# Recurrence of a Trainium2 kernel: second layer's chunk inputs as full-height matmuls, two source products in place of an added tile

## Chip, cores, metric

The kernel runs on all 8 cores of one Trainium2 chip, one batch row per core, without exchange between cores. The metric is device microseconds of the slowest core; the median of 3 runs is 1015.71 us (1015.68 to 1015.85).

## What is computed

The reference is a chain of four blocks on a 512 x 128 row (a memory filter, six layers of windowed attention with feed-forward, a gated two-layer recurrence, a mixture of experts). The change touches the recurrence alone:

```
def lru_layer(x, Wi, Wif, Whf, bhf, h0):
    ni = tanh(x @ Wi.T);  fi = x @ Wif.T
    def step(h, (ni_t, fi_t)):
        g = sigmoid(h @ Whf.T + bhf + fi_t)
        return h + g * (tanh(ni_t) - h)
for i in range(2):
    h = lru_layer(h, lWi[i], lWif[i], lWhf[i], lbhf[i], l_init_hidden[i])
```

There are 512 steps in each of two layers, and the second layer reads the first one's outputs.

## The kernel before

`stage_recurrence` (from L1271) runs both layers in one loop over steps `s`. Layer 0 is at its step `t = s`, layer 1 at `t = s - LAG`, with `LAG = CH + 5 = 21` and chunks of `CH = 16` steps. All data lies with the 128 features on the partitions. The state is held as `v = h - tn`, where `tn` is the twice-tanh'd candidate of the step, so `h` itself is `v + tn`.

One step of one layer ("cell") is this loop over three engines. PE makes the gate's sum for step t in PSUM (`product`, L1476), four matmuls of 32 output columns each, with weights that were scaled by the last state (`scaled_w`) and with one moving column, the last sigmoid (`kept_part`). ACT takes the sigmoid of that one column (L1689). DVE makes the new state from it with a scan over two columns (L1829), and then scales the 128x128 weights by the new state for PE's step after next (L1783). A step of the loop is two products, two sigmoids, two scans and two scalings, as both layers are under way at once from step 21 to step 511. PE starts the products of step s when ACT has made the sigmoids of step s-1 and DVE the scaled weights for them; it waits for `kept_scaled`, which counts both.

The gate's sum of layer 1 for a whole chunk (`a1`, 16 columns), and its candidate (`ni1`, 16 columns), come from layer 0's outputs of that chunk. Before, DVE adds `v + tn` into a tile `h0` at the last step of a chunk (L1838, phase 15 of the chunk), and counts `h_made`. In the next four steps PE makes, one per step behind the two products of the step: `ni1` from `W_I` and `h0` (phase 0, behind a wait for `h_made`), the part of `a1` from `W_IF` and `h0` (phase 1), the bias (phase 2), and the part from `W_HF` and layer 1's own `tn` (phase 3). Each is a `product` of four 32-column matmuls with 16 moving columns. ACT takes tanh twice of the 16 columns (L1693, L1697) and DVE takes differences of them (`change`, L1793, phase 3).

All matrices are fp32, and the trace shows each fp32 matmul as two passes, each with its own weight load. So a `product` is 8 loads and 8 matmuls; a matmul of full height (128 output columns) is 2 loads and 2 matmuls.

Engines run their own instruction streams in order; the order above is written out by hand. The first layer's inputs are made 128 steps at a time by single full-height matmuls (`early`, with the `Entry` helpers: L154, L167, L184, L202, L1493, L1496, L1499), placed at steps that have a place in `TICK`, which leaves out the phases of the chunk products. SP and POOL do nothing in the loop that it waits for: there are no DMAs in it but loads for the next stage.

Of the kernel before, what the change touches and what calls it, by code (L numbers as in the profile page):

```python
# [8 lines left out]
ALU = mybir.AluOpType  # L9
# [4 lines left out]
NCORES, SEQ, D = 8, 512, 128  # L14
P = 128
# [1255 lines left out]
def stage_recurrence(nc, ins, keep):  # L1271
    CH = 16
    NCH = SEQ // CH
    LAG = CH + 5
    COLS = 32
    UNITS = SEQ // P
    HALF = SEQ // 2
    W_I, W_IF, W_HF = (0, 3), (1, 4), (2, 5)
# [1 line left out]
    EPS = 1e-5  # L1280
    HI, LO = 0, 1

    AT_INPUT, AT_FORGET, AT_BIAS, AT_HIDDEN = 0, 1, 2, 3
    AT_TANH, AT_TANH_TANH, AT_CHANGE, AT_H = 1, 2, 3, CH - 1

    (TOTAL, DEVIATION, SQUARE, COPY, VARIANCE, FLOOR, DIAG, SPREAD, SCALE, SQUARE_X, RMS, RMS_FLOOR_AT, RMS_DIAG, RMS_SPREAD, NORMED,
     CANDIDATE, TANH, TANH_TANH) = 0, 2, 4, 5, 6, 8, 11, 13, 15, 17, 19, 21, 24, 26, 28, 30, 32, 33
    BIAS, FORGET, HIDDEN, CHANGE = 31, 32, 36, 37
    EARLY = 38

    TICK = {s: k for k, s in enumerate(s for s in range(SEQ + LAG) if s % CH not in (AT_INPUT, AT_FORGET, AT_BIAS, AT_HIDDEN))}
    ticks_before = lambda step: sum(s < step for s in TICK)


# [3 lines left out]
    with ExitStack() as ctx:  # L1298
        f = Frame(nc, ctx, "rec")
        x, x0 = keep["x"], keep["x0"]  # L1300
        w, vec = keep["lru_w"], keep["lru_vec"]
        ident, ones, mean = keep["ident"], keep["ones"], keep["mean"]
# [5 lines left out]
        centring, bias, xn, tn = keep["centring"], keep["bias"], keep["xn"], keep["tn"]  # L1308
# [3 lines left out]
        v = [state[n][:, V, :] for n in range(2)]  # L1312
        step_to = [state[n][:, TO, :] for n in range(2)]
        factor = [f.sb(f"factor{n}", [P, 2, SEQ]) for n in range(2)]
        kept_part = [factor[n][:, 1, :] for n in range(2)]
        h0 = f.sb("h0", [P, SEQ])
        scaled_w = [f.sb(f"scaled_w{n}", [P, 2, P]) for n in range(2)]

        hid = f.sb("hid", [P, SEQ])
# [46 lines left out]
        a1 = [f.ps("a1even", [P, BANK]), f.ps("a1odd", [P, BANK])]  # L1366
        ni1 = f.ps("ni1", [P, BANK])
# [11 lines left out]
        ni1_in, ni1_done, tn1_done = f.sem("ni1_in"), f.sem("ni1_done"), f.sem("tn1_done")  # L1379
        tn_done = [keep["tn_done"], tn1_done]  # L1380
        a_in = [f.sem(f"a_in{n}") for n in range(2)]
        delta = [f.sem(f"delta{n}") for n in range(2)]
        h_made = f.sem("h_made")
        a_ps = [f.sem(f"a_ps{n}") for n in range(2)]

        kept_scaled = [f.sem(f"kept_scaled{n}") for n in range(2)]
        v_done = [f.sem(f"v_done{n}") for n in range(2)]
# [29 lines left out]
        def cells(s):  # L1417

            return [(n, s - LAG * n) for n in range(2) if 0 <= s - LAG * n < SEQ]

        def making(s, at):

            r, k = divmod(s, CH)
            return r - 1 if r >= 1 and k == at and r <= NCH else None

        def column(n, t):

            if n == 0:
                return a0[t // P % 2][:, t % P:t % P + 1]
            return a1[t // CH % 2][:, t % CH:t % CH + 1]  # L1430

        def inputs0(u):

            return a0[u % 2][:, 0:P]

        def beside(s, early):

            if s not in TICK:
                return
            for u, at in EARLY_AT.items():  # L1440
                k = TICK[s] - at
                if (BIAS if u == 1 else 0) <= k < EARLY:
                    early(u, k)
# [28 lines left out]
        def _(pe):  # L1472
            def product(out, weights, src, start, stop):

                for m in range(0, P, COLS):
                    last = pe.matmul(out[m:m + COLS, :], weights[:, m:m + COLS], src, start=start, stop=stop, skip_group_check=True)  # L1476
                return last

            def early(u, k):
                if k == DEVIATION:  # L1480
                    entry.pe_deviation(pe, u)
                if k == VARIANCE:
                    entry.pe_variance(pe, 2 * u)
                if k == SPREAD:
                    entry.pe_spread(pe, 2 * u)
                if k == RMS:
                    entry.pe_variance(pe, 2 * u + 1)
                if k == RMS_SPREAD:
                    entry.pe_spread(pe, 2 * u + 1)
                if k == CANDIDATE:  # L1490
                    entry.pe_candidate(pe, u)
                if k == BIAS:
                    pe.matmul(inputs0(u), bias[:, 0, :], ones[:, :], start=True, stop=False, skip_group_check=True)  # L1493
                if k == FORGET:
                    pe.wait_ge(keep["xn_done"], u + 1)
                    pe.matmul(inputs0(u), w[:, W_IF[0], :], unit(xn, u), start=False, stop=False, skip_group_check=True)  # L1496
                if k == HIDDEN:
                    pe.wait_ge(tn_done[0], u + 1)
                    pe.matmul(inputs0(u), w[:, W_HF[0], :], unit(tn[:, 0, :], u), start=False, stop=True, skip_group_check=True).then_inc(a_in[0], 1)  # L1499
# [108 lines left out]
            for k in (BIAS, FORGET, HIDDEN):  # L1608
                early(0, k)
            for s in range(SEQ + LAG):  # L1610
                for n, t in cells(s):

                    if t:
                        pe.wait_ge(kept_scaled[n], 2 * t)
                        product(column(n, t), scaled_w[n][:, (t - 1) % 2, :], kept_part[n][:, t - 1:t], False, True).then_inc(a_ps[n], 1)
                r = making(s, AT_INPUT)
                if r is not None:

                    pe.wait_ge(h_made, r + 1)
                    steps = slice(r * CH, (r + 1) * CH)  # L1620
                    product(ni1[:, steps], w[:, W_I[1], :], h0[:, steps], True, True).then_inc(ni1_in, 1)
                r = making(s, AT_FORGET)
                if r is not None:
                    product(a1[r % 2][:, 0:CH], w[:, W_IF[1], :], h0[:, r * CH:(r + 1) * CH], True, False)
                r = making(s, AT_BIAS)
                if r is not None:
                    product(a1[r % 2][:, 0:CH], bias[:, 1, :], ones[:, 0:CH], False, False)
                r = making(s, AT_HIDDEN)
                if r is not None:

                    pe.wait_ge(tn1_done, r + 1)
                    product(a1[r % 2][:, 0:CH], w[:, W_HF[1], :], tn[:, 1, r * CH:(r + 1) * CH], False, True).then_inc(a_in[1], 1)
                beside(s, early)
            cell(0)
            cell(1)
# [31 lines left out]
        def _(act):  # L1667
# [13 lines left out]

            for s in range(SEQ + LAG):
                for n, t in cells(s):
# [95 lines left out]
        def _(dve):  # L1779
            def scale_weights(n, t):  # L1780

                dve.wait_ge(v_done[n], t + 1)
                dve.tensor_scalar(scaled_w[n][:, t % 2, :], w[:, W_HF[n], :], v[n][:, t:t + 1], None, ALU.mult).then_inc(kept_scaled[n], 1)  # L1783

            def begin(n):

                dve.wait_ge(tn_done[n], 1)
                dve.tensor_tensor(v[n][:, 0:1], tn[:, n, 0:1], tn[:, n, 1:2], ALU.subtract).then_inc(v_done[n], 1)
                scale_weights(n, 0)

            def change(n, first, last):

                return dve.tensor_tensor(step_to[n][:, first:last], tn[:, n, first + 1:last + 1], tn[:, n, first + 2:last + 2], ALU.subtract)  # L1793
# [23 lines left out]
            begin(0)  # L1817
            for s in range(SEQ + LAG):
                for n, t in cells(s):

                    dve.wait_ge(kept_scaled[n], 2 * (t + 1))
                    size = P if n == 0 else CH
                    if t % size == 0:

                        dve.wait_ge(delta[n], t // size + 1)
                    if t % size == size - 1:

                        dve.wait_ge(delta[n], min(t // size + 2, SEQ // size))
                    dve.tensor_tensor_scan(state[n][:, BEFORE:TO, t + 1], factor[n][:, :, t], state[n][:, V:TO + 1, t], 0.0,  # L1829
                                           ALU.mult, ALU.add).then_inc(v_done[n], 1)  # L1830
                for n, t in cells(s):
                    if t + 1 < SEQ:
                        scale_weights(n, t + 1)
                if s % CH == AT_H and s < SEQ:

                    r = s // CH
                    dve.wait_ge(v_done[0], (r + 1) * CH + 1)
                    dve.tensor_tensor(h0[:, r * CH:(r + 1) * CH], v[0][:, r * CH + 1:(r + 1) * CH + 1],  # L1838
                                      tn[:, 0, r * CH + 2:(r + 1) * CH + 2], ALU.add).then_inc(h_made, 1)
                r = making(s, AT_CHANGE)  # L1840
                if r is not None:
                    dve.wait_ge(tn1_done, r + 1)
                    change(1, max(r * CH - 1, 0), SEQ if (r + 1) * CH == SEQ else (r + 1) * CH - 1).then_inc(delta[1], 1)
                    if r == 0:
                        begin(1)
                beside(s, early)

            for b in range(2):
# [280 lines left out]
```

## Time and profile before

| | |
|---|---|
| median of 3 runs | 1015.71 us |
| the profiled execution's own time | 1015.84 us |
| its span on the slowest core (core 2) | 1013.8 us |
| spans of the 8 cores | 1008.3 to 1013.8 us |
| recurrence loop, first to last scan | 617.5 to 954.1 us |
| DVE busy in the whole span | 85% |
| PE busy in the whole span | 83% |

The profile is of one execution. Times are us from the span's start unless marked ns. PE is the matmul row, PEld the weight loads, DVE VectorE, ACT ScalarE. "x8" behind a row is the number of instructions merged in it. A releaser in brackets is what ended the idle time ahead of the row.

### The profile page before, as it was taken

The page shows a single profiled execution, that of the slowest core. Times are in us where ns is not written, and L with a number is a line of the kernel's source. Part 1 is how long each engine was busy: PE and PEld are TensorE (multiplying, and loading weights), DVE is VectorE, ACT ScalarE, POOL GpSimd, SP SyncE. Part 2 cuts the span into 40 slices and gives each one's busy share as a digit, 9 for nine tenths or more (in the row PEclk, how much of TensorE's full clock was granted, in tenths as well). Part 3 has the DMA queues.
Part 4 walks back from the last instruction along what each step waited for, and adds up shares of the span by engine and source line. Part 5 has one row for each costly group of instructions (what it writes and reads, how often), then busy time and mean ns, then how long its engine had stood idle before and what let it go on. Part 6 is the DMA issues. An engine that isn't in the chain of part 4 may idle for free. (4 is left out here: it accounts for less than half of the span.)

```text
span 1013.8 us, 37535 instructions; the slowest of 8 cores (1008.3 to 1013.8 us)
## 1 busy us (share of the span) xinstructions
PE 837.4 (83%) x14665; PEld 666.3 (66%) x14714; DVE 858.1 (85%) x3410; ACT 663.4 (65%) x2474; POOL 441.3 (44%) x366
## 2 busy tenths in 40 slices
PE   7368999998999999999998855788788877787686
PEld 3246777777777777777777744666666666666553
DVE  7277999899899899889988325999999999999775
ACT  1137988998889899899988712554555555555333
POOL 0258878887788877878868202000000000000103
PEclk9679999999999999999999975555555555555589
DMA  4202022010210202112020001000000000000000
GB/s 113 74 11 79 13 65 79 13 56 13 90 56 12 80 12 63 36 61 56 12 76 21 1 1 29 5 4 5 4 4 4 5 4 4 5 4 4 2 1 10
DMA packets 16544, 30.07 MB, mean 30 GB/s; under 512 B 4056, under 2 KB 7408, under 8 KB 16368
## 3 DMA queue, kind: packets, MB, share of 16 engines
q1 hardware_dynamic: 16368, 27.68, 9.5%
q8 instruction: 116, 1.90, 0.8%
q14 instruction: 60, 0.49, 0.2%
HBM read 21.12 MB, written 0.26 MB: 21 GB/s over the span
## 5 line engine op out<-in xcount | busy, mean ns | idle before, releaser
L1783 DVE TENSOR_SCALAR sb_rec_scaled_w<-sb_keep_lru_w,sb_rec_state 128x128 f32<-128x128 f32 x1024 | 246.3, 281 | 1.6
L943 POOL TENSOR_TENSOR sb_lay_rn<-sb_lay_floor,sb_keep_power 128x8 f32<-128x8 f32 x96 | 165.9, 1728 | 76.3 <-DVE sb_lay_floor L1100 72.7
L821 ACT ACTIVATE sb_lay_prob<-ps_lay_bankS,sb_lay_nmax,sb_lay_rn 128x128 f32<-128x128 f32 x384 | 170.6, 473 | 7.7 <-DVE sb_lay_nmax L1118 7.6
L1829 DVE TENSOR_TENSOR_SCAN sb_rec_state<-sb_rec_factor,sb_rec_state 128x2 f32<-128x2 f32 x1024 | 143.6, 160 | 13.6 <-ACT sb_rec_factor L1689 5.7
L564 PE MATMUL ps_lay_bankA<-sb_keep_wqkv,sb_lay_xs 128*128 128x512 f32 x432 | 134.4, 429 | 20.1 <-DVE sb_keep_wqkv L1022 13.2
L951 POOL TENSOR_TENSOR sb_lay_rot<-sb_lay_rot,sb_lay_rotb 128x512 f32<-128x512 f32 x96 | 121.9, 1270 | 11.7 <-DVE sb_lay_rotb L1068 10.7
L1476 PE MATMUL ps_keep_a0even<-sb_rec_factor,sb_rec_scaled_w 128*32 128x1 f32 x2040 | 72.8, 202 | 29.2 <-ACT sb_rec_factor L1689 6.8
L564 PEld LDWEIGHTS ps_lay_bankA<-sb_keep_wqkv,sb_lay_xs 128*128 128x128 f32 x432 | 74.6, 195 | 33.7 <-issue 13.5
L1476 PE MATMUL ps_keep_a0odd<-sb_rec_factor,sb_rec_scaled_w 128*32 128x1 f32 x2048 | 73.0, 202 | 26.0 <-DVE sb_rec_scaled_w L1783 4.8
L1689 ACT ACTIVATE sb_rec_factor<-ps_keep_a0even 128x1 f32<-128x1 f32 x256 | 43.8, 171 | 75.7 <-PE ps_keep_a0even L1476 75.3
L1689 ACT ACTIVATE sb_rec_factor<-ps_keep_a0odd 128x1 f32<-128x1 f32 x256 | 43.8, 171 | 71.2 <-PE ps_keep_a0odd L1476 71.1
L1476 PEld LDWEIGHTS ps_keep_a0even<-sb_rec_factor,sb_rec_scaled_w 128*32 128x32 f32 x2040 | 51.9, 142 | 52.0 <-DVE sb_rec_scaled_w L1783 30.0
L821 ACT ACTIVATION_READ_ACCUMULATOR sb_lay_prob<-ps_lay_bankS,sb_lay_nmax,sb_lay_rn 128x1 f32 x384 | 84.6, 220 | 0.0
L1476 PEld LDWEIGHTS ps_keep_a0odd<-sb_rec_factor,sb_rec_scaled_w 128*32 128x32 f32 x2048 | 52.1, 141 | 48.4 <-DVE sb_rec_scaled_w L1783 33.3
L1759 POOL TENSOR_TENSOR sb_rec_base<-sb_keep_x,sb_keep_xn 128x256 f32<-128x256 f32 x2 | 1.7, 837 | 175.1 <-DVE sb_rec_state L1829 175.1
L1476 PE MATMUL ps_rec_a1odd<-sb_rec_factor,sb_rec_scaled_w 128*32 128x1 f32 x2048 | 72.3, 201 | 4.7 <-ACT sb_rec_factor L1689 4.3
L1093 DVE TENSOR_REDUCE sb_lay_ss<-sb_lay_sq 128x8 f32<-128x512 f32 x96 | 64.9, 676 | 10.5 <-ACT sb_lay_sq L785 10.5
L1476 PE MATMUL ps_rec_a1even<-sb_rec_factor,sb_rec_scaled_w 128*32 128x1 f32 x2040 | 72.2, 201 | 0.8 <-ACT sb_rec_factor L1689 0.5
L1107 DVE TENSOR_REDUCE sb_lay_smax<-ps_lay_bankS 128x8 f32<-128x1024 f32 x48 | 58.5, 1219 | 16.1 <-PE ps_lay_bankS L643 14.4
L176 POOL TENSOR_TENSOR sb_rec_in_rstd<-sb_rec_in_var,sb_keep_power 128x1 f32<-128x1 f32 x4 | 2.2, 550 | 159.9 <-DVE sb_rec_in_var L172 159.9
L785 ACT ACTIVATE sb_lay_sq<-ps_lay_bankA 128x512 f32<-128x512 f32 x96 | 59.9, 626 | 17.7 <-PE ps_lay_bankA L564 15.7
L1068 DVE TENSOR_TENSOR sb_lay_rotb<-ps_lay_bankA,sb_lay_tab 128x256 f32<-128x256 f32 x192 | 71.2, 411 | 0.0
(351 smaller groups left out, 2171.2 us busy)
## 6 DMA issues: line engine op xcount, KB each, us to landing
sb_keep_wraw<-att_wqkv SPq DMA_DIRECT2D x36, 256.0 KB, 5.9
sb_lay_vmix<-sb_lay_vtok SPq DMA_DIRECT2D x48, 128.0 KB, 2.3
sb_lay_wo<-att_wo SPq DMA_DIRECT2D x6, 512.0 KB, 4.6
sb_lay_w<-ffn_w SPq DMA_DIRECT2D x6, 384.0 KB, 4.7
sb_keep_wraw<-moe_w SPq DMA_DIRECT2D x6, 256.0 KB, 4.3
sb_lay_w<-ffn_w SPq DMA_DIRECT2D x6, 192.0 KB, 4.0
sb_lay_scale<-att_scale SPq DMA_DIRECT2D x6, 128.0 KB, 5.2
sb_keep_lru_w<-lru_w SPq DMA_DIRECT2D x1, 576.0 KB, 6.2
```

What stands on the lines that cost most here:

```text
L564: last = pe.matmul(bank[:, :], xs[a][:, i % 2, :], wqkv[c][:, j, :], start=(n == 0), stop=(n == 2))
L785: act.activation(sq[:, j % 2, :], bankA[j % 2][:, :], ACT.Square).then_inc(sq_done, 1)
L821: last = act.activation(prob[:, place, :], bankS[:, q % 2, k * P:(k + 1) * P], ACT.Exp, bias=nmax[:, place:place + 1], scale=rn[:, i % 2, ...
L943: pool.tensor_tensor(rn[:, i % 2, j, :], floor[:, i % 2, j, :], keep["power"][:, 0:1].broadcast_to([P, HB]), ALU.pow).then_inc(rn_done, 1)
L951: pool.tensor_tensor(rot[:, i % 2, j, :], rot[:, i % 2, j, :], rotb[:, j % 2, :], ALU.add).then_inc(added, 1)
L1068: last = dve.tensor_tensor(rotb[:, j % 2, :].rearrange("p (h e) -> p h e", e=DH)[:, :, a:a + H2], part[:, :, c:c + H2], sin, ALU.mult)
L1093: dve.tensor_reduce(ss[:, i % 2, j, :], sq[:, j % 2, :].rearrange("p (h e) -> p h e", e=DH), AX.X, ALU.add).then_inc(ss_done, 1)
L1107: dve.tensor_reduce(smax[:, g * 2 * HQ:(g + 1) * 2 * HQ], bankS[:, :, :].rearrange("p b (h e) -> p (b h) e", e=P), AX.X, ALU.max, negate=T ...
L1476: last = pe.matmul(out[m:m + COLS, :], weights[:, m:m + COLS], src, start=start, stop=stop, skip_group_check=True)
L1689: act.activation(factor[n][:, 1, t:t + 1], column(n, t), ACT.Sigmoid, scale=-1.0).then_inc(kept_scaled[n], 1)
L1783: dve.tensor_scalar(scaled_w[n][:, t % 2, :], w[:, W_HF[n], :], v[n][:, t:t + 1], None, ALU.mult).then_inc(kept_scaled[n], 1)
L1829: dve.tensor_tensor_scan(state[n][:, BEFORE:TO, t + 1], factor[n][:, :, t], state[n][:, V:TO + 1, t], 0.0, ALU.mult, ALU.add).then_inc(v_d ...
```

## The change

The tile `h0`, its add and `h_made` go. What `h0` was multiplied with is multiplied with `v` and with `tn` separately, and PSUM adds the two products. Every chunk product becomes one matmul of full height. There are now six of them in a chunk in place of four products: the bias at phase 15, `W_I` with `tn` at phase 0, `W_I` with `v` at phase 1, `W_IF` with both at phase 2, `W_HF` at phase 4. ACT's tanhs and DVE's `change` move by one step, and `change` ahead of the two scalings of its step; `LAG` becomes 22.

```diff
-    LAG = CH + 5
+    LAG = CH + 6
...
-    AT_INPUT, AT_FORGET, AT_BIAS, AT_HIDDEN = 0, 1, 2, 3
-    AT_TANH, AT_TANH_TANH, AT_CHANGE, AT_H = 1, 2, 3, CH - 1
+    AT_INPUT_TN, AT_INPUT, AT_FORGET, AT_HIDDEN = 0, 1, 2, 4
+    AT_TANH, AT_TANH_TANH, AT_CHANGE = 2, 3, 4
...
-    TICK = {s: k for k, s in enumerate(s for s in range(SEQ + LAG) if s % CH not in (AT_INPUT, AT_FORGET, AT_BIAS, AT_HIDDEN))}
+    TICK = {s: k for k, s in enumerate(s for s in range(SEQ + LAG) if s % CH > AT_HIDDEN)}
...
+        def after(r):
+            return tn[:, 0, r * CH + 2:(r + 1) * CH + 2]
+        def moved(r):
+            return v[0][:, r * CH + 1:(r + 1) * CH + 1]
...
+                if (s + 1) % CH == 0 and s < SEQ:
+                    pe.matmul(a1[s // CH % 2][:, 0:CH], bias[:, 1, :], ones[:, 0:CH], start=True, stop=False, skip_group_check=True)
+                r = making(s, AT_INPUT_TN)
+                if r is not None:
+                    pe.wait_ge(tn_done[0], min(r * CH // P + 2, UNITS) if (r + 1) * CH % P == 0 else r * CH // P + 1)
+                    pe.matmul(ni1[:, r * CH:(r + 1) * CH], w[:, W_I[1], :], after(r), start=True, stop=False, skip_group_check=True)
                 r = making(s, AT_INPUT)
                 if r is not None:
-                    pe.wait_ge(h_made, r + 1)
-                    steps = slice(r * CH, (r + 1) * CH)
-                    product(ni1[:, steps], w[:, W_I[1], :], h0[:, steps], True, True).then_inc(ni1_in, 1)
+                    pe.wait_ge(v_done[0], (r + 1) * CH + 1)
+                    pe.matmul(ni1[:, r * CH:(r + 1) * CH], w[:, W_I[1], :], moved(r), start=False, stop=True, skip_group_check=True).then_inc(ni1_in, 1)
                 r = making(s, AT_FORGET)
                 if r is not None:
-                    product(a1[r % 2][:, 0:CH], w[:, W_IF[1], :], h0[:, r * CH:(r + 1) * CH], True, False)
-                r = making(s, AT_BIAS)
-                if r is not None:
-                    product(a1[r % 2][:, 0:CH], bias[:, 1, :], ones[:, 0:CH], False, False)
+                    for src in (after(r), moved(r)):
+                        pe.matmul(a1[r % 2][:, 0:CH], w[:, W_IF[1], :], src, start=False, stop=False, skip_group_check=True)
                 r = making(s, AT_HIDDEN)
                 if r is not None:
                     pe.wait_ge(tn1_done, r + 1)
-                    product(a1[r % 2][:, 0:CH], w[:, W_HF[1], :], tn[:, 1, r * CH:(r + 1) * CH], False, True).then_inc(a_in[1], 1)
+                    pe.matmul(a1[r % 2][:, 0:CH], w[:, W_HF[1], :], tn[:, 1, r * CH:(r + 1) * CH], start=False, stop=True,
+                              skip_group_check=True).then_inc(a_in[1], 1)
...
-                for n, t in cells(s):
-                    if t + 1 < SEQ:
-                        scale_weights(n, t + 1)
-                if s % CH == AT_H and s < SEQ:
-                    r = s // CH
-                    dve.wait_ge(v_done[0], (r + 1) * CH + 1)
-                    dve.tensor_tensor(h0[:, r * CH:(r + 1) * CH], v[0][:, r * CH + 1:(r + 1) * CH + 1],
-                                      tn[:, 0, r * CH + 2:(r + 1) * CH + 2], ALU.add).then_inc(h_made, 1)
                 r = making(s, AT_CHANGE)
                 if r is not None:
                     dve.wait_ge(tn1_done, r + 1)
                     change(1, max(r * CH - 1, 0), SEQ if (r + 1) * CH == SEQ else (r + 1) * CH - 1).then_inc(delta[1], 1)
-                    if r == 0:
-                        begin(1)
+                for n, t in cells(s):
+                    if t + 1 < SEQ:
+                        scale_weights(n, t + 1)
+                if s == CH + AT_CHANGE:
+                    begin(1)
```

## Rows read from the trace of the kernel before

**Rows 1.** The page: span, and the granted TensorE clock in 40 slices.
```profile
span 1013.8 us, 37535 instructions; the slowest of 8 cores (1008.3 to 1013.8 us)
...
PEclk9679999999999999999999975555555555555589
```

**Rows 2.** Busy time by stretch: us and instructions per engine, granted clock, DMA.
```profile
640.00:660.00 20.00, 15.82 (x582) 12.92 (x577) 19.66 (x134) 11.10 (x70) 0.00 (x0) 0.50 0.02 5
...
955.00:958.00 3.00, 3.00 (x8) 2.37 (x8) 1.39 (x3) 1.27 (x3) 2.29 (x4) 0.50 0.00 0
958.60:961.60 3.00, 1.56 (x9) 1.06 (x7) 1.32 (x4) 1.44 (x4) 0.00 (x0) 1.00 0.00 0
```

**Rows 3.** Timeline of DVE, two chunk ends: start, us, engine, line, tiles.
```profile
833.40 0.17 DVE L1838 TENSOR_TENSOR sb_rec_h<-sb_rec_state,sb_keep_tn 128x16 f32<-128x16 f32 x1
...
842.11 0.28 DVE L1829 TENSOR_TENSOR_SCAN sb_rec_state<-sb_rec_factor,sb_rec_state 128x2 f32<-128x2 f32 x2
...
842.70 0.28 DVE L1829 TENSOR_TENSOR_SCAN sb_rec_state<-sb_rec_factor,sb_rec_state 128x2 f32<-128x2 f32 x2
...
843.28 0.17 DVE L1838 TENSOR_TENSOR sb_rec_h<-sb_rec_state,sb_keep_tn 128x16 f32<-128x16 f32 x1
```

**Rows 4.** The chain of work that ended last, from 842 to 845 us.
```profile
843.37 0.09 DVE sb_rec_h L1838
...
843.51 0.31 PE ps_rec_ni L1476 x7
...
844.18 0.26 DVE sb_rec_state L1829 x2
```

**Rows 5.** Timeline of weight loads, a step with a 16-column product in it.
```profile
844.20 0.20 PEld L1476 LDWEIGHTS ps_keep_a0even<-sb_rec_factor,sb_rec_scaled_w 128*32 128x32 f32 x8 [0.18 <-ACT sb_rec_factor L1689]
...
844.39 0.23 PEld L1476 LDWEIGHTS ps_rec_a1odd<-sb_keep_ones,sb_keep_bias 128*32 128x32 f32 x8
844.78 0.20 PEld L1476 LDWEIGHTS ps_keep_a0even<-sb_rec_factor,sb_rec_scaled_w 128*32 128x32 f32 x8 [0.16 <-ACT sb_rec_factor L1689]
```

**Rows 6.** Timeline of weight loads, a step with a full-height matmul of one column.
```profile
681.28 0.20 PEld L1476 LDWEIGHTS ps_keep_a0even<-sb_rec_factor,sb_rec_scaled_w 128*32 128x32 f32 x8 [0.19 <-DVE sb_rec_scaled_w L1783]
681.48 0.20 PEld L1476 LDWEIGHTS ps_rec_a1odd<-sb_rec_factor,sb_rec_scaled_w 128*32 128x32 f32 x8
681.69 0.50 PEld L167 LDWEIGHTS ps_rec_norm<-sb_keep_mean,sb_rec_in_sq 128*128 128x128 f32 x2
682.21 0.20 PEld L1476 LDWEIGHTS ps_keep_a0even<-sb_rec_factor,sb_rec_scaled_w 128*32 128x32 f32 x8
```

**Rows 7.** Timeline of DVE, the two steps around that matmul.
```profile
681.93 0.28 DVE L1829 TENSOR_TENSOR_SCAN sb_rec_state<-sb_rec_factor,sb_rec_state 128x2 f32<-128x2 f32 x2
...
682.76 0.27 DVE L1829 TENSOR_TENSOR_SCAN sb_rec_state<-sb_rec_factor,sb_rec_state 128x2 f32<-128x2 f32 x2 [0.16 <-ACT sb_rec_factor L1689]
```

**Rows 8.** Timeline of weight loads, a full-height matmul of 128 columns between late products.
```profile
703.77 0.20 PEld L1476 LDWEIGHTS ps_keep_a0odd<-sb_rec_factor,sb_rec_scaled_w 128*32 128x32 f32 x8 [0.22 <-issue]
...
704.09 0.50 PEld L1493 LDWEIGHTS ps_keep_a0even<-sb_keep_ones,sb_keep_bias 128*128 128x128 f32 x2
704.82 0.20 PEld L1476 LDWEIGHTS ps_keep_a0odd<-sb_rec_factor,sb_rec_scaled_w 128*32 128x32 f32 x8 [0.22 <-DVE sb_rec_scaled_w L1783]
```

**Rows 9.** Timeline of weight loads: two full-height matmuls of 8 columns, back to back.
```profile
965.57 0.93 PEld L1529 LDWEIGHTS ps_keep_a0odd<-sb_rec_gate,sb_keep_x 128*128 128x128 f32 x4
```

**Rows 10.** Timeline of weight loads while only layer 0 runs.
```profile
620.74 0.20 PEld L1476 LDWEIGHTS ps_keep_a0even<-sb_rec_factor,sb_rec_scaled_w 128*32 128x32 f32 x8 [0.22 <-issue]
620.96 0.50 PEld L1496 LDWEIGHTS ps_keep_a0odd<-sb_keep_xn,sb_keep_lru_w 128*128 128x128 f32 x2
621.68 0.20 PEld L1476 LDWEIGHTS ps_keep_a0even<-sb_rec_factor,sb_rec_scaled_w 128*32 128x32 f32 x8 [0.22 <-issue]
622.26 0.20 PEld L1476 LDWEIGHTS ps_keep_a0even<-sb_rec_factor,sb_rec_scaled_w 128*32 128x32 f32 x8 [0.38 <-ACT sb_rec_factor L1689]
622.84 0.20 PEld L1476 LDWEIGHTS ps_keep_a0even<-sb_rec_factor,sb_rec_scaled_w 128*32 128x32 f32 x8 [0.38 <-ACT sb_rec_factor L1689]
```

More of the change, by code:

```diff
@@ L1315, in stage_recurrence @@
         kept_part = [factor[n][:, 1, :] for n in range(2)]
-        h0 = f.sb("h0", [P, SEQ])
         scaled_w = [f.sb(f"scaled_w{n}", [P, 2, P]) for n in range(2)]
@@ L1382, in stage_recurrence @@
         delta = [f.sem(f"delta{n}") for n in range(2)]
-        h_made = f.sem("h_made")
         a_ps = [f.sem(f"a_ps{n}") for n in range(2)]
```

## Prediction

> **What bounds the kernel now.** I read the page first, for where the clock stands and how long the span is: 1013.8 us, and from the slice in which the recurrence begins the granted clock is about half [rows 1]. The recurrence, from 617.5 to 954.1 us, is a third of the span and holds the whole change, so I took its busy time by stretch next: in 20 us DVE works 19.66, PE 15.82, at a clock of 0.50, which is the 1.2 GHz level [rows 2]. DVE is full, but that is no proof that PE has room, as the two take turns in one loop. So I went to the timeline. Ordinary steps begin 0.59 us apart (842.11 to 842.70), and a chunk of 16 steps takes 9.88 us (from one add of h0 at 833.40 to the next at 843.28) [rows 3]. 16 x 0.59 is 9.44, so all the work per chunk that the change touches costs 0.44 us of the path now. The chain of waits shows where most of it sits: DVE's add of h0, PE's candidate product that waited for it, and the next scan late at 844.18 [rows 4].
>
> The reader is to see one thing more. The other chunk products of before cost no time: with the bias product between them the loads of two successive steps begin at 844.20 and 844.78, 0.58 apart [rows 5]. Four narrow matmuls slip in behind the step's own narrow ones.
>
> **What a full-height matmul costs in this loop.** The kernel before has such matmuls in the loop already, from the entry of the next 128 steps. One with a single moving column (L167) begins to load at 681.69, as the loads of the second cell's product, begun at 681.48, end 0.20 later; the next step's product begins at 682.21, so PE is held for 0.52 [rows 6]. On DVE the step becomes 0.83 (681.93 to 682.76), and the scan waited for ACT's sigmoid, which reads PE's sum [rows 7]. That is 0.24 over 0.59. One with 128 moving columns holds PE for 0.73 (704.09 to 704.82); there the step's products were late already and ran as fast as they can, 0.32 for both (703.77 to 704.09), and the whole step took 1.05 [rows 8].
>
> No full-height matmul with 16 moving columns is in the loop of before. It lies between 0.52 (1 column) and 0.73 (128 columns). I take 0.54: on a straight line 15/127 of the 0.21 between them is 0.025, and it is far nearer to the first. A step with one in it then takes 0.32 + 0.54 = 0.86, or 0.27 over 0.59. After one step of waiting the products no longer wait for anything but PE, so steps in a row cost this each time; 1.05 for 128 columns was such a step.
>
> The phase with two such matmuls in a row: four passes load for 0.93 us in all where two load for 0.50 [rows 6, 9], so the second matmul adds 0.43, and the step is 0.27 + 0.43 = 0.70 over.
>
> The row on 1 and 128 columns shows a price that grows with the columns. The Trainium skill, TensorEngine Tiling (Array Packing), Performance Considerations, has it that a matmul of one column takes as long as one of 60; by that each of the five stalls of a chunk is 0.025 less (4 us over 32 chunks), and the sum below comes to 1054.5 in place of 1058.5; it lies within the forecast's own range and shares its chance. No row here has a full-height matmul of between 1 and 128 columns in the loop.
>
> **The change, part by part.**
> - The add of h0, its wait and the four narrow products leave: -0.44 per chunk. That takes all of the path's cost per chunk of before, DVE's `change` with it.
> - Bias at phase 15, W_I with tn at phase 0, W_I with v at phase 1, W_HF at phase 4: 4 x 0.27 = 1.08. The scan that DVE has just ended at the first of them has a spare of about 0.1 against PE (681.28 to 682.21 is 0.93 on PE, where DVE's step is 0.83), and that is in the 0.24 already [rows 6, 7].
> - W_IF twice at phase 2: 0.70.
> - `change` (DVE, 0.17 at the same 16 columns as the add) now stands ahead of two scalings at phase 4: nothing, as PE is held by W_HF in that same step and needs those scalings a step later. With no such cover it costs at most its own time, which at 16 columns is like the add's 0.17 [rows 3], 5 us over all chunks.
> - The new waits cost nothing. W_I with v waits for the scan of the chunk's last step, but step 17's own product ahead of it already needed weights scaled after a later scan. The wait for `tn_done` is for units made over a hundred steps ago. `tn1_done` is ACT's second tanh one step earlier, as before. Behind each stand PE's products of the next step, and behind them ACT's sigmoids and DVE's scans.
> - LAG 22: one more step of one cell at the end, 0.58 [rows 10].
> - SP and POOL have no DMA or instruction moved. The early work shifts by a few steps; its matmuls are the same, and I count nothing for it (bound: some six of its matmuls may come to share a step with a chunk matmul, or cease to, at the 0.27 of a stall: 1.6 us either way).
>
> A chunk: 1.08 + 0.70 - 0.44 = +1.34 us. Thirty chunks are made while both cells run: +40.2. For the first and the last only one cell runs. There an ordinary step is 0.58 (622.26 to 622.84), and one with a full-height matmul is 0.22 of product (620.74 to 620.96) and 0.54, that is 0.76 and 0.18 over; five phases give 4 x 0.18 + 0.18 + 0.43 = 1.33, less what those chunks cost before (at most 0.44): about +1.0 each, +2.0 [rows 10]. With the 0.58 the sum is +42.8. On the profiled execution's own 1015.84 us it is 1058.6; that execution lies 0.13 above the median of 1015.71, so the median of after should be 1058.5.
>
> With the row of 128 columns as the price (0.73) each stall is 0.19 dearer: 5 x 0.19 x 32 = 30 us more, 1089. With one column (0.52) it is 1055.
>
> **The rivals.**
> - *The array changes between narrow and full height only at a small price.* The 0.54 holds 0.11 more than the 0.43 of two passes that follow full-height passes. If that 0.11 vanished (because the next narrow loads slip in earlier when operands are ready), five stalls of 31 chunks are 17 us shorter: 1041. For it: narrow products behind each other overlap. Against it: the loads in both directions begin just as the loads of the other kind end [rows 6, 8]. The Trainium skill, TensorEngine Tiling (Array Packing), Tiling Modes, says that a change of the tiling mode, other than a change of the tile, drains the array; rows 6 agree, with 0.01 from the end of one kind of load to the start of the other.
> - *The price is nearer the 128-column row, or the stalls add up*: between 1070 and 1089. For it: at phase 4 the loop has had one step only to recover. Against it: products that come late need only 0.32 of PE [rows 8], so a delay is not handed on.
> - *The other side: TensorE's clock.* Behind the loop PE makes full-height matmuls of 256 columns one after another, and from one stretch there to the next the granted clock goes from 0.50 to 1.00 [rows 2], 2.4 GHz. If the six full-height matmuls raised it in the loop, each would hold PE for about half, 0.27. A step is then 0.41 of products and 0.27, 0.68, less the 0.1 to spare: nothing over 0.59; the doubled phase is 0.2 over. A chunk costs 0.2 in place of 0.44: 31 x 0.24 = 7 us faster, 1008. It decides from the point where all five stalls of a chunk together are below 0.44, so about 0.09 each. Against it: the loop has full-height matmuls now, of up to 128 columns [rows 8], and its slices stay at half throughout [rows 1]; six more in a chunk, of 16 columns, are little beside what came before the rise.
>
> **How the numbers follow.** The forecast, 0.79: 1058.5, its own range 1050 to 1066. Cheap switching, 0.07: 1041 to 1050. Dearer, 0.08: up to 1089. The clock, 0.04; and 0.02 for something else that leaves the time where it is. The range of 8 in 10 is 1045 to 1070: it takes half of the cheap case and the near end of the dear one. A difference of 0.2% (2 us) is about what can be told from no change. Slower is every case but the last two: 0.94; same 0.02; faster 0.04.
>
> **What the profile of after would show.** The chunk 11.2 us long in place of 9.88, by scans of equal phase. The scans after phases 15, 0, 1 and 4 0.86 after the one before, that after phase 2 about 1.29, and all others 0.59. In each late one DVE idle ahead of the scan, with ACT's sigmoid named, and ahead of that ACT idle behind PE. In the chain, PE's share up and DVE's down. A granted clock of 0.50 throughout. The prediction is wrong if the full-height loads begin before the narrow ones end, if a late step is below 0.7, or if the clock rises in the loop.

## The result, and the profile after

| | before | after |
|---|---|---|
| median | 1015.78 us (4 runs) | 1057.44 us (4 runs) |
| range of the runs | 1015.68 to 1016.77 | 1057.26 to 1059.43 |
| span of the profiled execution | 1013.8 (core 2) | 1057.5 (core 1) |
| recurrence loop, first to last scan | 336.6 us | 378.8 us |

The change makes the kernel slower: 1.0412 times the time before, 95% interval 1.0394 to 1.043. That is 41.7 us between the medians; 42.8 was forecast. Between the two profiled executions the span grows by 43.7 us and the loop by 42.2, so the loss is in the loop.

The page of after, the lines that answer to [rows 1]:

```profile
span 1057.5 us, 36272 instructions; the slowest of 8 cores (1053.2 to 1057.5 us)
...
PEclk9669999999999999999999755555555555555589
```

The granted clock in the loop is half, as before. By stretch (us and instructions of PE, PEld, DVE, ACT and POOL, then the clock), answering to [rows 2], DVE is no longer full and PE is busier:

```profile
640.00:660.00 20.00, 17.12 (x492) 14.92 (x492) 17.73 (x117) 9.32 (x62) 0.00 (x0) 0.50 0.01 3
820.00:840.00 20.00, 17.20 (x488) 15.02 (x484) 18.15 (x119) 9.61 (x63) 0.00 (x0) 0.50 0.02 4
```

The scans of one chunk in the timeline of DVE of after, which answers to [rows 3]. The start of each pair of scans is the start of DVE's step:

```profile
841.20 0.27 DVE L1841 TENSOR_TENSOR_SCAN sb_rec_state<-sb_rec_factor,sb_rec_state 128x2 f32<-128x2 f32 x2 [0.61 <-ACT sb_rec_factor L1701]
...
841.80 0.28 DVE L1841 TENSOR_TENSOR_SCAN sb_rec_state<-sb_rec_factor,sb_rec_state 128x2 f32<-128x2 f32 x2
842.00 0.17 DVE L1805 TENSOR_TENSOR sb_rec_state<-sb_keep_tn 128x16 f32<-128x16 f32 x1
...
842.64 0.27 DVE L1841 TENSOR_TENSOR_SCAN sb_rec_state<-sb_rec_factor,sb_rec_state 128x2 f32<-128x2 f32 x2
...
848.55 0.28 DVE L1841 TENSOR_TENSOR_SCAN sb_rec_state<-sb_rec_factor,sb_rec_state 128x2 f32<-128x2 f32 x2
...
849.41 0.27 DVE L1841 TENSOR_TENSOR_SCAN sb_rec_state<-sb_rec_factor,sb_rec_state 128x2 f32<-128x2 f32 x2 [0.19 <-ACT sb_rec_factor L1701]
...
850.27 0.27 DVE L1841 TENSOR_TENSOR_SCAN sb_rec_state<-sb_rec_factor,sb_rec_state 128x2 f32<-128x2 f32 x2 [0.18 <-ACT sb_rec_factor L1701]
...
851.13 0.27 DVE L1841 TENSOR_TENSOR_SCAN sb_rec_state<-sb_rec_factor,sb_rec_state 128x2 f32<-128x2 f32 x2 [0.18 <-ACT sb_rec_factor L1701]
...
852.41 0.27 DVE L1841 TENSOR_TENSOR_SCAN sb_rec_state<-sb_rec_factor,sb_rec_state 128x2 f32<-128x2 f32 x2 [0.61 <-ACT sb_rec_factor L1701]
```

Take differences. From 841.20 to 852.41, two scans of equal phase, a chunk takes 11.21 us. The late steps end at 849.41, 850.27 and 851.13 (0.86 each), at 852.41 (1.28) and at 842.64 (0.84); all others are 0.59 or 0.60. DVE stands idle ahead of the late scans, with ACT named, except ahead of that at 842.64.

ACT is not the cause, and the chain of waits of after says so. It answers to [rows 4]: PE's two products and its full-height matmul follow on each other, step after step, with neither ACT nor DVE in between.

```profile
848.92 0.22 PE ps_keep_a0even L1482 x8
849.14 0.11 PE ps_rec_a1even L1482 x8
849.24 0.54 PE ps_rec_ni L1629 x2
849.78 0.22 PE ps_keep_a0even L1482 x8
850.00 0.11 PE ps_rec_a1even L1482 x8
850.10 0.54 PE ps_rec_ni L1634 x2
850.64 0.22 PE ps_keep_a0even L1482 x8
850.86 0.11 PE ps_rec_a1even L1482 x8
850.96 0.96 PE ps_rec_a1odd L1638 x4
```

Each full-height matmul of 16 columns is 0.54 of the chain, the pair of W_IF 0.96, the two narrow products 0.22 and 0.11. The timeline of weight loads of after, in the same columns as [rows 6], shows the seams: the narrow loads end at 849.16 and the full ones begin at 849.17; those end at 849.67 and the next narrow ones begin at 849.71.

```profile
848.93 0.23 PEld L1482 LDWEIGHTS ps_rec_a1even<-sb_rec_factor,sb_rec_scaled_w 128*32 128x32 f32 x8
849.17 0.50 PEld L1629 LDWEIGHTS ps_rec_ni<-sb_keep_tn,sb_keep_lru_w 128*128 128x128 f32 x2
849.71 0.20 PEld L1482 LDWEIGHTS ps_keep_a0even<-sb_rec_factor,sb_rec_scaled_w 128*32 128x32 f32 x8
```

### The profile page after: what moved, and what is told of

Read it like the earlier page. It is cut to its first block and busy times, and to the rows that moved or that the text cites. A ratio compares the mean times of both kernels' runs of the same rounds, so it can differ in the third digit from the quotient of the medians.

```text
span 1057.5 us, 36272 instructions; the slowest of 8 cores (1053.2 to 1057.5 us)
## 1 busy us (share of the span) xinstructions
PE 901.3 (85%) x14074; PEld 732.7 (69%) x14074; DVE 866.0 (82%) x3378; ACT 655.9 (62%) x2474; POOL 441.4 (42%) x366
```

## The experiments

The recurrence loop is the time from the first scan to the last in each profile. The first four experiments ran on one chip, where the kernel before took 1018.5 us, the other three on another, where it took 1018.47; so the ratios and the loop say more than the medians. "Chunk" is a chunk into which no work of the entry falls.

| kernel | median, us | ratio to before (95%) | chunk, us | loop, us |
|---|---|---|---|---|
| before | 1015.78 | 1 | 9.88 | 336.6 |
| after | 1057.44 | 1.0412 (1.0394 to 1.043) | 11.21 | 378.8 |
| narrow chunk matmuls | 1006.74 | 0.989 (0.9863 to 0.9916) | 9.51 | 326.9 |
| before, with full height | 1051.22 | 1.0333 (1.03 to 1.0365) | 11.00 | 371.3 |
| W_IF in two steps | 1056.08 | 1.0361 (1.0331 to 1.0392) | 11.06 | 373.8 |
| bias of 60 columns | 1063.62 (one run) | | 11.28 | 381.1 |
| halves of 64 columns | 1021.28 (one run) | | 9.99 | 340.3 |
| narrow, entry too | 1001.96 | 0.984 (0.9826 to 0.9854) | 9.51 | 321.0 |
| narrow chunk matmuls again | 1007.79 | 0.9901 (0.9887 to 0.9915) | 9.53 | 328.4 |

**All of the change but the full height.** The same six matmuls in the same phases, each through `product`:

```diff
-                    pe.matmul(a1[s // CH % 2][:, 0:CH], bias[:, 1, :], ones[:, 0:CH], start=True, stop=False, skip_group_check=True)
+                    product(a1[s // CH % 2][:, 0:CH], bias[:, 1, :], ones[:, 0:CH], True, False)
...
-                        pe.matmul(a1[r % 2][:, 0:CH], w[:, W_IF[1], :], src, start=False, stop=False, skip_group_check=True)
+                        product(a1[r % 2][:, 0:CH], w[:, W_IF[1], :], src, False, False)
...
```

> All of the change but the full height: the six chunk matmuls of each chunk are four 32-column matmuls each, in the phases of the changed kernel. Theory A (the full height is the loss): the steps after phases 15, 0, 1 and 2 return to 0.59 us, phase 4 costs at most 0.17 for the moved difference, a chunk takes 9.45 to 9.6 us in place of 9.88 before and 11.21 after, and the time is 1003 to 1008 us, faster than before. Rival B (the two products in place of one and the moved order are the loss): late steps stay, a chunk takes over 10.5 us, the time is over 1035 us.

The chunk is 9.51 us and the kernel is 1.1% faster than before. The phase with both W_IF matmuls, in the timeline of weight loads:

```profile
847.40 0.20 PEld L1482 LDWEIGHTS ps_keep_a0even<-sb_rec_factor,sb_rec_scaled_w 128*32 128x32 f32 x8
847.59 0.20 PEld L1482 LDWEIGHTS ps_rec_a1odd<-sb_rec_factor,sb_rec_scaled_w 128*32 128x32 f32 x8
847.67 0.23 PEld L1482 LDWEIGHTS ps_rec_a1even<-sb_keep_tn,sb_keep_lru_w 128*32 128x32 f32 x8
847.78 0.23 PEld L1482 LDWEIGHTS ps_rec_a1even<-sb_rec_state,sb_keep_lru_w 128*32 128x32 f32 x8
847.99 0.20 PEld L1482 LDWEIGHTS ps_keep_a0even<-sb_rec_factor,sb_rec_scaled_w 128*32 128x32 f32 x8
```

The second begins 0.11 after the first, and the next step's product begins 0.59 after this one's: the two W_IF products cost the step nothing. What is left of the chunk's cost over 16 x 0.59 is 0.07, and it is at phase 4, in the timeline of DVE:

```profile
839.72 0.28 DVE L1840 TENSOR_TENSOR_SCAN sb_rec_state<-sb_rec_factor,sb_rec_state 128x2 f32<-128x2 f32 x2
839.92 0.17 DVE L1804 TENSOR_TENSOR sb_rec_state<-sb_keep_tn 128x16 f32<-128x16 f32 x1
...
840.39 0.28 DVE L1840 TENSOR_TENSOR_SCAN sb_rec_state<-sb_rec_factor,sb_rec_state 128x2 f32<-128x2 f32 x2
```

That step is 0.67: `change` costs 0.08 when no PE stall covers it. In the kernel before it stood behind the scalings, ahead of the scans of the next step, and the two steps on either side of those scans took 0.67 and 0.66 (timeline of DVE of before):

```profile
845.37 0.28 DVE L1829 TENSOR_TENSOR_SCAN sb_rec_state<-sb_rec_factor,sb_rec_state 128x2 f32<-128x2 f32 x2
...
845.96 0.17 DVE L1793 TENSOR_TENSOR sb_rec_state<-sb_keep_tn 128x16 f32<-128x16 f32 x1
846.04 0.35 DVE L1829 TENSOR_TENSOR_SCAN sb_rec_state<-sb_rec_factor,sb_rec_state 128x2 f32<-128x2 f32 x2
...
846.70 0.28 DVE L1829 TENSOR_TENSOR_SCAN sb_rec_state<-sb_rec_factor,sb_rec_state 128x2 f32<-128x2 f32 x2
```

So of the 0.37 us that a chunk is shorter than before, 0.07 comes from the new place of `change` (0.15 to 0.08). The other 0.30 are the two steps that held the add of h0 and the wait for it, 0.67 and 0.81 before, which are back at 0.59. In this kernel DVE is busy all of the time, which the row by stretch shows (third number behind the length), and the chain of waits from 846 to 849.5 us holds no PE:

```profile
820.00:840.00 20.00, 17.41 (x648) 14.79 (x648) 20.00 (x139) 11.94 (x72) 0.00 (x0) 0.50 0.02 5
...
by line: DVE sb_rec_scaled_w L1794 67.0%; DVE sb_rec_state L1840 34.2%
```

PE is at 17.41 of 20 us here, more than the 17.20 of after: by its busy share alone nobody could tell which of the two kernels waits for PE.

**The full height alone.** The kernel before, h0 kept, with its four products as single matmuls:

```diff
-                    product(ni1[:, steps], w[:, W_I[1], :], h0[:, steps], True, True).then_inc(ni1_in, 1)
+                    pe.matmul(ni1[:, steps], w[:, W_I[1], :], h0[:, steps], start=True, stop=True, skip_group_check=True).then_inc(ni1_in, 1)
...
```

> The kernel before with its four chunk products at full height, h0 and its phases kept. Theory A: each holds PE 0.54 us in place of about 0.1, so phase 0, which waits for h0 already, takes 1.27 us in place of 0.81, phases 1 to 3 take 0.86, a chunk is 11.0 to 11.1 us and the time 1050 to 1054 us. Rival B: four matmuls with no second source cost little, a chunk stays under 10.3 us and the time under 1030 us.

The chunk is 11.00 us. Its scans in the timeline of DVE:

```profile
849.48 0.17 DVE L1838 TENSOR_TENSOR sb_rec_h<-sb_rec_state,sb_keep_tn 128x16 f32<-128x16 f32 x1
849.56 0.23 DVE L1829 TENSOR_TENSOR_SCAN sb_rec_state<-sb_rec_factor,sb_rec_state 128x2 f32<-128x2 f32 x2
...
850.80 0.27 DVE L1829 TENSOR_TENSOR_SCAN sb_rec_state<-sb_rec_factor,sb_rec_state 128x2 f32<-128x2 f32 x2 [0.56 <-ACT sb_rec_factor L1689]
...
851.66 0.27 DVE L1829 TENSOR_TENSOR_SCAN sb_rec_state<-sb_rec_factor,sb_rec_state 128x2 f32<-128x2 f32 x2 [0.18 <-ACT sb_rec_factor L1689]
...
852.52 0.27 DVE L1829 TENSOR_TENSOR_SCAN sb_rec_state<-sb_rec_factor,sb_rec_state 128x2 f32<-128x2 f32 x2 [0.18 <-ACT sb_rec_factor L1689]
```

1.24 for the phase that waits for h0 (0.81 before; 1.27 was expected), 0.86 for the two after it. Width alone, with no second source and no move, makes the loop 34.7 us longer, which is most of the loss of 42.2.

**The two W_IF matmuls in two steps.**

```diff
-                r = making(s, AT_FORGET)
-                if r is not None:
-                    for src in (after(r), moved(r)):
+                for at, part in ((AT_FORGET, after), (AT_FORGET + 1, moved)):
+                    r = making(s, at)
+                    if r is not None:
+                        src = part(r)
```

> The changed kernel with the two W_IF matmuls in two steps (phases 2 and 3). Theory A (a full-height matmul holds PE 0.54 us, of which a step has 0.27 to spare): the 1.29 us step becomes two of 0.86, a chunk is 0.16 us shorter at 11.05, the time about 1052.5 us. Rival (the delay adds up by matmul wherever it stands, or the step before phase 4 was needed to recover): a chunk stays at 11.2 or more, 1057 us or more.

The chunk is 11.06, and the loop 5.0 us shorter than that of after. The median, 1056.08, is 3.6 us above the 1052.5 that was expected; on this chip the kernel before took 2.7 us more, too. Six late steps now follow on each other at 0.86, the last of them that of phase 4. So a step in between was not needed to recover, and nothing piles up: the price is by step, with 0.27 of PE's hold hidden in each.

**60 columns in the bias matmul.**

```diff
-                    pe.matmul(a1[s // CH % 2][:, 0:CH], bias[:, 1, :], ones[:, 0:CH], start=True, ...
+                    pe.matmul(a1[s // CH % 2][:, 0:60], bias[:, 1, :], ones[:, 0:60], start=True, ...
```

> The changed kernel with 60 columns in the bias matmul in place of 16 (the added 44 are never read). Straight line between 1 and 128 columns (0.00167 us a column): the step after phase 15 takes 0.93 us in place of 0.86, the time rises by 2.3 us. Flat price up to 60 columns (the Trainium skill, TensorEngine Tiling (Array Packing), Performance Considerations): that step stays at 0.86 us and the time does not move.

The step after phase 15 in the timeline of DVE:

```profile
852.42 0.28 DVE L1841 TENSOR_TENSOR_SCAN sb_rec_state<-sb_rec_factor,sb_rec_state 128x2 f32<-128x2 f32 x2
...
853.36 0.27 DVE L1841 TENSOR_TENSOR_SCAN sb_rec_state<-sb_rec_factor,sb_rec_state 128x2 f32<-128x2 f32 x2 [0.27 <-ACT sb_rec_factor L1701]
...
854.22 0.27 DVE L1841 TENSOR_TENSOR_SCAN sb_rec_state<-sb_rec_factor,sb_rec_state 128x2 f32<-128x2 f32 x2 [0.18 <-ACT sb_rec_factor L1701]
```

0.94 for the widened matmul, 0.86 for the next one of 16 columns. The loop is 2.3 us longer than that of after (381.1 and 378.8). So 44 columns more cost 0.08, or 0.0018 us a column; the straight line said 0.07. The median of the one run is 6 us up, more than the loop; the rest lies outside it. On this chip the kernel before took 2.7 us more, and this execution's loop began at 620.9, that of after at 618.4; one run doesn't settle more.

**Halves of 64 columns.** Each chunk matmul as two of 64 output columns:

```diff
+            def halves(out, weights, src, start, stop):
+                for m in range(0, P, 64):
+                    last = pe.matmul(out[m:m + 64, :], weights[:, m:m + 64], src, start=start, stop=stop, skip_group_check=True)
+                return last
...
```

> The changed kernel with each chunk matmul as two of 64 columns in place of one of 128 (two such matmuls can stand side by side in the array, like the four of 32). Theory: what holds PE is that loads of another width than the loop's own 32 columns begin only as those end, and the other way round, so two halves still make late steps; loading half the columns each they are cheaper: late steps of 0.70 to 0.80 us, a chunk of 10.2 to 10.8, about 1028 to 1045 us. Rival: only a load over all 128 columns is dear, and anything narrower slips in like the four narrow ones: late steps of 0.59 to 0.62, a chunk under 9.7, about 1007 us.

Neither expectation was met: the late steps are 0.65, a chunk is 9.99, and the one run took 1021.28 us. The timeline of weight loads, a phase with one such matmul and the one with two:

```profile
848.27 0.29 PEld L1481 LDWEIGHTS ps_rec_ni<-sb_rec_state,sb_keep_lru_w 128*64 128x64 f32 x4
848.60 0.20 PEld L1487 LDWEIGHTS ps_keep_a0even<-sb_rec_factor,sb_rec_scaled_w 128*32 128x32 f32 x8
...
848.93 0.29 PEld L1481 LDWEIGHTS ps_rec_a1odd<-sb_keep_tn,sb_keep_lru_w 128*64 128x64 f32 x4
849.09 0.34 PEld L1481 LDWEIGHTS ps_rec_a1odd<-sb_rec_state,sb_keep_lru_w 128*64 128x64 f32 x4
849.47 0.20 PEld L1487 LDWEIGHTS ps_keep_a0even<-sb_rec_factor,sb_rec_scaled_w 128*32 128x32 f32 x8
```

One holds PE for 0.33 (848.27 to 848.60), two for 0.54 (848.93 to 849.47). The second adds 0.21, where it adds 0.42 at 128 columns (0.96 less 0.54) and 0.11 at 32 (847.67 to 847.78 with narrow chunk matmuls). So two passes cost by the width of each load: 0.11, 0.21, 0.42. The loads of tiles that stand side by side overlap; the eight of a narrow product take 0.20 to 0.23 in all. What the first chunk matmul costs beyond that is 0.12 at 64 columns and 0.12 at 128. The narrow product right behind it pays too: in the chain of after it takes 0.22, and the next one, which follows on its own width, 0.11. So going to another width and back costs a late step about 0.22 in all, the same for both widths: 0.86 is 0.22 for two narrow products, 0.42 for the wide loads and 0.22 for the change. The Trainium skill, TensorEngine Tiling (Array Packing), Tiling Modes, says that a change of the tiling mode drains the array. The seams in the weight loads of after agree, with 0.01 and 0.04 between loads of one width and of the other; what within the change takes the 0.22 is not shown. I had expected late steps of 0.70 to 0.80: loads of half the width saved more than I allowed for.

**The entry's matmuls narrow too.** On top of the narrow chunk matmuls, those of `early` in the loop go through `product`, for example:

```diff
-                    pe.matmul(inputs0(u), bias[:, 0, :], ones[:, :], start=True, stop=False, skip_group_check=True)
+                    product(inputs0(u), bias[:, 0, :], ones[:, :], True, False)
...
-                    entry.pe_spread(pe, 2 * u)
+                    entry.pe_spread(pe, 2 * u, once)
...
```

> The narrow chunk matmuls of the first run here, and also the entry's full-height matmuls in the loop (deviation, variance, spread, candidate, and the three of the first layer's inputs) as four of 32 columns each. Theory: steps of 1.05 us with 128 columns fall to about 0.75, as the columns still have to be streamed, and those of 0.83 with one column to 0.59: 3 to 6 us less than the narrow chunk matmuls alone. Rival: with 128 moving columns streaming is the price and width makes no difference: within 1 us of it.

> The narrow chunk matmuls of the first run again, for a comparison on one chip: 0.989 of the kernel before.

On one chip: 1001.96 us against 1007.79, 5.8 us less, and the fastest version here. It is the same effect on matmuls that the change had not touched. The steps of [rows 8] fall from 1.05 to 0.65; I expected 0.75, for the streaming of the 128 columns. In the timeline of DVE:

```profile
701.14 0.28 DVE L1847 TENSOR_TENSOR_SCAN sb_rec_state<-sb_rec_factor,sb_rec_state 128x2 f32<-128x2 f32 x2
...
701.79 0.26 DVE L1847 TENSOR_TENSOR_SCAN sb_rec_state<-sb_rec_factor,sb_rec_state 128x2 f32<-128x2 f32 x2
...
702.43 0.26 DVE L1847 TENSOR_TENSOR_SCAN sb_rec_state<-sb_rec_factor,sb_rec_state 128x2 f32<-128x2 f32 x2
```

## Why the prediction was right, point by point

- *A full-height matmul of 16 columns holds PE 0.54 us.* The chain of after shows 0.54, and the slope it was taken by held at 60 columns (0.0018 a column against 0.0017). The flat price up to 60 columns, which would have given 1054.5, did not hold: 0.08 more for 44 columns.
- *Late steps of 0.86, as two late products take 0.32.* 0.86 in the three phases 15, 0 and 1; the narrow products 0.22 and 0.11 in the chain. The 0.32 was read as the fastest that they can run. It is what they take behind a full-height matmul: half of the change of width lies in it.
- *The step with two, 1.29.* 1.28.
- *Phase 4, 0.86.* This step of the sum missed a little: 0.84. On PE's side it holds: the sigmoids of that step begin at 841.58 and 842.44, 0.86 apart, and DVE's scalings end at 842.56, 0.08 ahead of the scan at 842.64. The scan that begins the step, at 841.80, came 0.02 later than its sigmoid allowed, as DVE was still at the scalings of the step before. That `change` costs nothing there is also shown by the run with W_IF in two steps, where phase 4 took 0.86 with `change` in it; without the cover it costs 0.08, half of the 0.17 that I had set as its bound.
- *The chunk, 11.22 us (9.88 + 1.34).* 11.21. *The loop's ends:* by the starts of the scans, the steps from 32 to 511 take 39.7 us more (40.2 forecast), those before them 1.1 (1.0 forecast) and those behind them 1.5 (1.6 forecast, with the added step). So the parts of the sum hold, and not only its total; the 0.5 in the middle is about the 0.02 of phase 4 over thirty chunks.
- *The new waits cost nothing.* The chain of after goes through them without a stop: PE follows PE there.
- *Cheap switching as a rival.* The 0.11 set for it is there (0.12 by the halves), and it was paid at each late step. It was the smaller part of the 0.54: 0.42 is the width of the loads. The 0.11 was only half of what the change of width costs, as it left out the 0.11 in the narrow product behind. Of the 0.53 by which a full-height matmul costs a late step more than the 0.11 of a narrow product, 0.31 is width and 0.22 the change.
- *The clock as a rival.* It stayed at 0.50 in the loop, in after and with the narrow matmuls.
- What the change was to take off the path it did take off: without the full height, the missing add and the new place of `change` make a chunk 0.37 us shorter than before (9.88 to 9.51), 8 to 10 us in the loop.

## What to carry to other kernels

In a loop whose engines take turns, price an added matmul by how long it holds the array until the loop's own next load begins, and take that from the nearest matmul of the same height that already stands in the loop. Where few columns move, the loads and the change of width are the price: the same product as four 32-column matmuls side by side held PE for 0.11 us, as one of 128 columns for 0.54, although it is a quarter of the instructions. Look for such matmuls elsewhere in the loop too: here they gave another 6 us.

## What the runs showed of the hardware

- Two fp32 passes of a matmul that follows on one of its own width cost 0.11 us at 32 output columns (four side by side), 0.21 at 64 (two), 0.42 at 128, all at the granted clock of 0.50.
- Going from 32 columns to 64 or 128 and back cost about 0.22 us on top, the same for both: 0.12 in the wider matmul (0.33 against 0.21, 0.54 against 0.42) and 0.11 in the narrow product behind it (0.22 against 0.11).
- 44 more moving columns (60 in place of 16) in a full-height matmul cost a late step 0.08 us.
- A matmul of 128 moving columns, which at full height made a step 0.46 us longer than an ordinary one (1.05), made it 0.06 longer with narrow tiles (0.65). I had expected the streaming of the columns to cost more.
